# The first four graphs of a two-layer graph kernel: weight loads, weight turning, and the split of W1 rearranged

### What does this kernel compute?

```python
def layer0(x, adj, Wq, Wk, Wv, Wo, bo, gamma, beta):
    Q, K, V = x @ Wq, x @ Wk, x @ Wv
    sc = einsum('bld,bmd->blm', Q, K) / sqrt(256)
    sc = where(adj == 0, -inf, sc)
    sc = where(all(adj == 0, axis=-1, keepdims=True), 0.0, sc)
    out = softmax(sc) @ V
    return layer_norm(x + out @ Wo + bo, gamma, beta)

def layer1(adj, hid, W, b, gamma, beta):
    parts = []
    for j in (1, 2):
        mask = (adj == j).astype(float32)
        weight = mask / (mask.sum(-1, keepdims=True) + 1e-13)
        parts.append(weight @ hid)
    out = relu(concatenate(parts, -1) @ W + b) + hid
    return layer_norm(out, gamma, beta)
```

### What does the change do?

- ScalarE issues the loads of Wv and Wo directly behind that of Wk and no longer waits for Wq and Wk in between. SyncE's load of graph 0's adjacency comes after that wait in place of before it.
- Wq and Wk are turned one half (128 columns) at a time, alternately, each half into a bank of its own, four in all. VectorE copies the two halves of Wq, ScalarE those of Wk, and the product Wq Wk^T runs first over the first halves, then over the second. The filler transposes go from 8 and 4 to 6 and 6. Wv is turned into another bank.
- W1's high part (ScalarE) comes before graph 1's exponentials in place of after its value part. Its low part goes from VectorE (ahead of graph 3's scores) to GpSimd (between the bias additions of graphs 1 and 2), with semaphores of its own.
- VectorE makes the second half of graph 3's masks straight after the first, in place of after graph 3's attention residual.

```diff
+        wq_ps, wk_ps, wv_ps = (BS, BN0), (BN1, BZ1), BN0
...
             sp.dma_start(wq_s[:, :, :], Wq.rearrange("(c p) e -> p c e", p=P)).then_inc(qk_in, 16)
             load_blocks(0, 0)
+            sp.wait_ge(qk_in, 32)
             load_adj(0, 0)
-            sp.wait_ge(qk_in, 32)
             load_blocks(0, 1)
...
-            def turn_weight(w, ps):
-
-                for n in range(C):
-                    for e in range(C):
+            def turn_weight(w, ps, halves):
+
+                for e in halves:
+                    for n in range(C):
                         turned_w = ps[:, e * D:(e + 1) * D].rearrange("p (k j q) -> p j k q", k=C, q=Q)
                         mm = pe.transpose(turned_w[:, n * C:(n + 1) * C, :, :],
                                           w[:, n, e * P:(e + 1) * P], ident[:, :])
...
+            def query_weights(parts):
+
+                for e in range(C):
+                    pe.wait_ge(wqT_out, e + 1)
+                    pe.wait_ge(wkT_out, e + 1)
+                    for k in range(C):
+                        mm = pe.matmul(parts[k], wqT[:, e, k * P:(k + 1) * P], wkT[:, e, :],
+                                       start=(e == 0), stop=(e == C - 1))
+                        if e == C - 1:
+                            mm.then_inc(w_made, 1)
...
             pe.wait_ge(qk_in, 32)
-            turn_weight(wq_s, BS)
-            turn_weight(wk_s, BN0)
-            keep_busy(8)
-            pe.wait_ge(wT_out, 2)
-            weight_product(wqT, wkT, (BZ0[:, 0:D], BV[:, 0:D]))
+            for e in range(C):
+                turn_weight(wq_s, wq_ps[e], (e,))
+                turn_weight(wk_s, wk_ps[e], (e,))
+            keep_busy(6)
+            query_weights((BZ0[:, 0:D], BV[:, 0:D]))
             pe.wait_ge(vo_in, 32)
-            turn_weight(wv_s, BN1)
-            keep_busy(4)
+            turn_weight(wv_s, wv_ps, range(C))
+            keep_busy(6)
             pe.wait_ge(w_hi_set, C)
             query(0, 0)
...
             turn_prob(0, 3)
-            pe.wait_ge(w_ready, C + 2)
+            pe.wait_ge(w1_ready, 1)
             pe.wait_ge(nb_hi_set, C)
...
             act.dma_start(wk_s[:, :, :], Wk.rearrange("(c p) e -> p c e", p=P)).then_inc(qk_in, 16)
-            act.wait_ge(qk_in, 32)
             for w, s in ((Wv, wv_s), (Wo, wo_s)):
...
+            for e in range(C):
+                act.wait_ge(wT_made, 2 * e + 2)
+                act.activation(wkT[:, e, :], wk_ps[e][:, e * D:(e + 1) * D], ACT.Copy).then_inc(wkT_out, 1)
             x_hi(0, 0)
...
             x_hi(0, 2)
+            act.wait_ge(w1_in, 16)
+            act.activation(flat(w1_hi), flat(w1_s), ACT.Copy).then_inc(w1_hi_set, 1)
             exponentials(0, 1)
             value_hi(0, 1)
-            act.wait_ge(w1_in, 16)
-            act.activation(flat(w1_hi), flat(w1_s), ACT.Copy).then_inc(w_hi_set, 1)
             prob_hi(0, 1)
...
-            copy_turned(0, wqT, BS)
-            copy_turned(1, wkT, BN0)
+            for e in range(C):
+                dve.wait_ge(wT_made, 2 * e + 1)
+                dve.tensor_scalar(wqT[:, e, :], wq_ps[e][:, e * D:(e + 1) * D], -1.0, None, ALU.mult)\
+                   .then_inc(wqT_out, 1)
...
             attention_residual(0, 2, 1)
             attention_residual(0, 2, 0)
-            weight_lo(C + 1, flat(w1_lo), flat(w1_s), flat(w1_hi))
             score(0, 3, 0)
             score(0, 3, 1)
...
             masks(0, 3, 0)
+            masks(0, 3, 1)
             z_first(0, 0, 1)
             z_second(0, 0, 1)
...
             attention_residual(0, 3, 1)
             attention_residual(0, 3, 0)
-            masks(0, 3, 1)
...
             pool.wait_ge(bo_in, 16)
-            for g in range(3):
+            for g in range(2):
                 x_bias(0, g)
+            pool.wait_ge(w1_hi_set, 1)
+            pool.tensor_tensor(w1_lo[:, :, :], w1_s[:, :, :], w1_hi[:, :, :].bitcast(F32), ALU.subtract)\
+                .then_inc(w1_ready, 1)
+            x_bias(0, 2)
             statistics(0, 0, 0)
```

More of the change, by code:

```diff
@@ L121, in gnn_kernel @@
         qk_in, vo_in, w1_in = (sem(n) for n in ("qk_in", "vo_in", "w1_in"))
-        gamma_set = sem("gamma_set")
+        gamma_set, w1_hi_set, w1_ready = (sem(n) for n in ("gamma_set", "w1_hi_set", "w1_ready"))
         bo_in, b1_in, ln_in = sem("bo_in"), sem("b1_in"), [sem("ln0_in"), sem("ln1_in")]
@@ L130, in gnn_kernel @@
         zeros_set, ident_set, const_set = sem("zeros_set"), sem("ident_set"), sem("const_set")
-        wT_made, wT_out, w_made, w_hi_set, w_ready = (
-            sem(n) for n in ("wT_made", "wT_out", "w_made", "w_hi_set", "w_ready"))
+        wT_made, wqT_out, wkT_out, wvT_out, w_made, w_hi_set, w_ready = (
+            sem(n) for n in ("wT_made", "wqT_out", "wkT_out", "wvT_out", "w_made", "w_hi_set", "w_ready"))
         xT_made, q_made, v_made, s_made, z_made, pT_made, o_made, nb_made = (
@@ L438, in _ @@
             pe.wait_ge(qk_in, 32)
-            turn_weight(wq_s, BS)
-            turn_weight(wk_s, BN0)
-            keep_busy(8)
-            pe.wait_ge(wT_out, 2)
-            weight_product(wqT, wkT, (BZ0[:, 0:D], BV[:, 0:D]))
+            for e in range(C):
[3 more added lines that the diff above has]
+            query_weights((BZ0[:, 0:D], BV[:, 0:D]))
             pe.wait_ge(vo_in, 32)
-            turn_weight(wv_s, BN1)
-            keep_busy(4)
+            turn_weight(wv_s, wv_ps, range(C))
+            keep_busy(6)
             pe.wait_ge(w_hi_set, C)
             query(0, 0)
-            pe.wait_ge(wT_out, 3)
+            pe.wait_ge(wvT_out, 1)
             weight_product(wvT, wo_s, (BZ1[:, 0:D], BZ1[:, D:2 * D]))
@@ L698, in low @@
                 return dve.tensor_tensor(lo, full, hi.bitcast(F32), ALU.subtract)
[L700 to L706, removed]
             def weight_lo(n, lo, full, hi):
@@ L903, in _ @@
                 weight_lo(k, wqk_lo[:, k, :], bank_k[:, 0:D], wqk_hi[:, k, :])
-            copy_turned(2, wvT, BN1)
+            dve.wait_ge(wT_made, 2 * C + 1)
+            dve.tensor_copy(flat(wvT), wv_ps[:, :]).then_inc(wvT_out, 1)
             masks(0, 0, 0)
-            dve.wait_ge(wT_out, 2)
+            dve.wait_ge(wvT_out, 1)
             x_turned(0, 1)
```

### What does the profiler show before the change?

The page is one execution under the profiler, slowest core; times in us unless marked ns, Lnnn a source line. Parts: engine busy times, 40 slices in busy tenths (PEclk is TensorE's granted clock), DMA queues, the critical chain, the costliest instruction groups (busy, mean ns, idle before and its releaser), DMA issues.

```text
span 376.5 us, 10104 instructions
## 1 busy us (share of the span) xinstructions
PE 360.7 (96%) x2746; PEld 344.9 (92%) x2746; DVE 327.0 (87%) x1075; ACT 332.7 (88%) x834; POOL 310.6 (83%) x391
## 2 busy tenths in 40 slices
PE   7999998999999999999999999999999999999971
PEld 6898897999999999999999999999999999999961
DVE  2798887998988999898889988988998998889884
ACT  2579969999999999999999999999999999999972
POOL 0228799889988988899888889988898899989973
PEclk9999999999999999999999999999999999999998
DMA  7749526254455434444543444355444445532212
GB/s 185 220 120 164 124 64 163 82 139 116 112 139 139 112 105 118 125 107 130 139 126 109 106 125 125 106 139 139 109 120 106 125 103 134 140 85 57 56 33 82
DMA packets 98256, 44.51 MB, mean 118 GB/s; under 512 B 71360, under 2 KB 98240, under 8 KB 98240
## 3 DMA queue, kind: packets, MB, share of 16 engines
q1 hardware_dynamic: 97136, 43.28, 44.9%
q10 hardware_dynamic: 1104, 1.05, 0.9%
HBM read 27.53 MB, written 8.39 MB: 95 GB/s over the span
## 4 chain that ended last, share of the span: by engine, by line
PE 85%; POOL 4%; ACT 3%; DMA 2%; DVE 2%; issue 2%; POOLq 0%; ACTq 0%; DVEq 0%
PE bank L305 22%; PE bank L301 22%; PE bank L302 22%; PE bank L347 14%; PE bank L391 4%; DMA wq_s<-in_L_gnn_Wq_dram 1%; DMA wo_s<-in_L_gnn_Wo_dram 1%; ACT prob L545 1%; POOL rstd L1009 1%; POOL x_bo L1046 1%; POOL h_lo L1039 1%; ACT y L507 1%; DVE w_lo L698 1%; PE bank L326 0%; DVE z_a L739 0%
## 5 line engine op out<-in xcount | busy, mean ns | idle before, releaser
L507 ACT ACTIVATE y<-y,affine 128x256 f32<-128x256 f32 x124 | 67.8, 596 | 9.0 <-POOL affine L1015 7.4
L518 ACT ACTIVATE square<-y,ln_sum 128x256 f32<-128x256 f32 x124 | 61.7, 500 | 11.0 <-DVE y L767 10.9
L301 PE MATMUL bank<-w_lo,nb_hi 128*128 128x256 f32 x256 | 68.9, 291 | 1.4 <-ACT nb_hi L567 1.4
L302 PE MATMUL bank<-w_hi,nb_hi 128*128 128x256 f32 x256 | 66.2, 281 | 0.0
L1046 POOL TENSOR_TENSOR x_bo<-x_s,bo_r 128x512 f32<-128x512 f32 x32 | 41.5, 1296 | 21.1 <-DMA bo_r<-in_L_gnn_bo_dram 10.6
L305 PE MATMUL bank<-w_hi,nb_lo 128*128 128x256 f32 x256 | 51.7, 283 | 0.9 <-DVE nb_lo L698 0.9
L698 DVE TENSOR_TENSOR nb_lo<-bank,nb_hi 128x512 fp32r<-128x512 f32 x64 | 43.8, 688 | 8.4 <-ACT nb_hi L567 8.3
L301 PEld LDWEIGHTS bank<-w_lo,nb_hi 128*128 128x128 f32 x256 | 48.3, 189 | 2.2 <-ACT nb_hi L567 2.2
L1009 POOL TENSOR_TENSOR rstd<-var_eps,minus_half 128x2 f32<-128x2 f32 x64 | 44.9, 701 | 5.0
L302 PEld LDWEIGHTS bank<-w_hi,nb_hi 128*128 128x128 f32 x256 | 48.3, 189 | 0.0
L720 DVE TENSOR_SCALAR_CACHE_REDUCE mask_n<-adj_s 128x256 bf16<-128x256 int32 x128 | 48.1, 413 | 0.1
(11 more groups left out here) (129 smaller groups left out, 1240.0 us busy)
## 6 DMA issues: line engine op xcount, KB each, us to landing
x_blocks<-in_x_dram SPq DMA_DIRECT2D x128, 64.0 KB, 2.4
adj_s<-in_adj_dram SPq DMA_DIRECT2D x32, 256.0 KB, 2.8
x_s<-in_x_dram SPq DMA_DIRECT2D x32, 256.0 KB, 2.9
out_dram<-y SPq DMA_DIRECT2D x31, 256.0 KB, 2.2
mask_t<-mask_n SPq DMA_TRANSPOSE x64, 2.4
w_s<-in_L_gnn_W_dram SPq DMA_DIRECT2D x1, 512.0 KB, 5.5
wk_s<-in_L_gnn_Wk_dram ACTq DMA_DIRECT2D x1, 256.0 KB, 3.8
wq_s<-in_L_gnn_Wq_dram SPq DMA_DIRECT2D x1, 256.0 KB, 5.2
```

Of the source, the lines that this page charges most:

```text
L301: pe.matmul(dst, a_hi, b_lo, start=(n == 0), stop=False)
L302: pe.matmul(dst, a_hi, b_hi, start=False, stop=False)
L507: act.activation(y, y, ACT.Identity, bias=affine[:, g % 2, layer, 0, t:t + 1], scale=affine[:, g % 2, layer, 1, t:t + 1]).then_inc(norm_se ...
L518: act.activation(square[:, T * layer + t, :], (o_ps, z_ps)[layer][t][:, 0:D] if g == G - 1 else y[:, t, :], ACT.Square, scale=-float(D), b ...
```

### What were the times without the change?

| | |
|---|---|
| time, median of 3 | 378.32 us (377.98 to 378.83) |
| the profiled execution | 378.29 us, its span 376.5 us |
| TensorE matmul busy (PE) | 360.7 us, 96% |
| VectorE (DVE), ScalarE (ACT), GpSimd (POOL) busy | 87%, 88%, 83% |
| granted TensorE clock | 0.997 of full speed |
| chain of work that ended last | PE 85%, POOL 4%, ACT 3%, DMA 2%, DVE 2%, issue 2% |
| `w_s` (W1), 512 KB, from issue to landing | 5.5 us |
| `wk_s` and `wq_s`, 256 KB each | 3.8 us, 5.2 us |

### Did it help?

New time over old: 0.9968, so close to no change.

The changed kernel takes 377.55 us (median of 16 runs, 376.96 to 379.09) against 378.57 us (16 runs, 377.82 to 380.31) of the kernel before. The ratio is 0.9968 with a 95% interval of 0.9954 to 0.9981, so about 1.2 us less by the ratio and 1.0 by the medians. The profiled execution took 377.06 us with a span of 375.3 us, against 376.5 us of span before.

The account below looks back on a forecast made before the run. TensorE, full from 60 us, was taken as the bound, so only gains before that count. 378.3 less 0.8 us (start) and 0.8 us (W1) gives 376.7 us, range 375.5 to 377.9.

Parts of the forecast that it names:

- The frame: TensorE from 60 us: the end moves as its full stretch's start does; GpSimd's 42 to 57 us chain only passes shifts on.
- The start: First 12 us: product Wq Wk^T near 7.0 us, first query at about 10.2 to 10.6, gaining about 0.8 us.
- The allowance of 0.3 us for a later Wq: At the start: Wv and Wo share the DMA engines with Wq, so 0.3 us allowed for its later landing.
- the prediction's slower case: Wq and graph 0's blocks over 1 us later, masks delaying low parts 0.8 us: 379.2 us; slower by over 0.2%, chance 0.05.
- W1: Before graph 3's scores: low part off VectorE, free on GpSimd, gaining about 0.8 us for TensorE and GpSimd's chain.
- the gain for GpSimd: GpSimd's multiply beside W1's low part takes 2.26 us against about 1.29 for its like, so nearly 1 us is lost.
- The masks: Graph 3's second masks, 0.7 us moved ahead of the adding of W1's products: counted as nothing.

### Why was the prediction right in its range and too large in its gain?

**What caused the gain.** The early requests of Wv and Wo. Before, TensorE stood until Wo was there, requested at 6.4 us and landed at 10.5 us in the profiled execution, and the first query started at 11.3 to 11.4 us in three executions with the old requests, whether Wq had landed at 5.2 or 5.9 (in a fourth, in which TensorE ran at a slow pace, at 12.2). With Wv and Wo requested from 1.3 us on, and graph 0's adjacency behind them, Wo lands at 7.3 to 7.9 us and the query starts at 10.2 to 10.6 us in the four profiled executions of such kernels. From about 60 us to beyond 340 us TensorE is busy without a break, and this full stretch begins 47.8 to 48.0 us after the first query in all eight executions, so the shift of about 1 us reaches the end. With the requests, W1 and the masks as changed but Wq and Wk turned whole, the kernel ran at 0.9978 of the time before (0.9968 to 0.9988), and the changed kernel beside it at 0.9981.

**The frame, right.** The prediction said that the end moves by as much as the start of the full stretch and by nothing else. That start moved from 59.41 to 58.15 us, 1.26 us, and the span fell by 1.2 us. It also said that GpSimd's chain from 42 to 57 us passes on a shift of its start and no more. So it does: from GpSimd's low part of h to the last step of its statistics ahead of the stretch it is 14.4 us in both kernels, and from there to the stretch 2.89 us in all eight executions. What it did not count is scatter of the execution: in two of eight, one of them the changed kernel itself, a mask that a DMA turns came late near the end and cost 0.7 us.

**The start, forecast 0.8 us: right in size, partly for wrong reasons.** The profiles show 0.8 to 1.2 us. The prediction counted the turning by halves and the freeing from Wo together. The halves give nothing: alone they left the first query at 11.39 us behind Wo (ratio 1.0014, 0.9999 to 1.0028), and with them taken out of the changed kernel no loss was seen. Even where they bring the product Wq Wk^T forward, from about 7.6 to 6.9 us, graph 0's blocks then end the wait. The allowance of 0.3 us for a later Wq was not needed: with Wv and Wo beside it TensorE began to turn weights at 4.9 to 5.6 us, against 5.2 to 5.9 us with the old requests. That a loss and a gain which both failed to appear left the size right is luck.

What did come later are graph 0's blocks. The slowest of their four requests took 3.6 to 4.2 us from issue to landing with the old requests and 5.1 to 5.6 us with the new; VectorE turned them at 6.55 us in one execution with the old and waits for them until 7.9 to 8.4 us with the new. That part of the prediction's slower case (Wq and the blocks over 1 us later, and another 0.8 us for low parts held back by the moved masks) is true; the rest of it did not come. In two of the four executions the first query waited for what is made from them (8.01 to 10.24 us, 8.36 to 10.59 us, 2.23 us each), which stops the gain at about 1 us. The Trainium skill, "DMA: Bandwidth & Descriptors", section "Issuing engines are not separate DMA queues", says that requests of different issuing engines share the same DMA engines; the traces agree, with the later blocks. The total given for that slower case, 379.2 us, does not follow from its terms: over 1 us and 0.8 us on top of the forecast 376.7 us make about 378.5 us.

**W1, forecast 0.8 us: this is the step that failed.** Moved alone, W1's split gave a ratio of 0.9997 (0.9983 to 1.0011), and the full stretch came only 0.2 us nearer to the first query (47.83 instead of 48.00 us). The prediction took TensorE's rest of 0.76 us ahead of graph 3's turned probabilities as the price of the 2.22 us for which VectorE made W1's low part. But the rest ended on ScalarE's exponentials, and ScalarE works its program in order: a mask was running until 39.03 us, and the exponentials began at 39.12 us. With the stop gone they began 0.2 us earlier, right behind the mask, and TensorE still rested 0.57 us. The wait had two causes in parallel, and the one removed ended later than the other by 0.2 us only.

The second half of that step, the gain for GpSimd, went the same way. Its multiply did fall from 2.26 to 1.29 us. The next thing on its chain, the low part of h, waits for ScalarE's high part, which stands behind the turned probabilities: GpSimd's idle time in front of it grew from 0.91 to 1.68 us and took the gain. The Trainium skill, "SBUF — State Buffer", section "Who interferes with whom", says that a VectorE operation with two inputs in SBUF contends with a GpSimd operation that reads SBUF. The traces agree: the multiply took 2.26 us where W1's low part ran on VectorE for its first 1.1 us, 1.29 us without it.

**The masks, forecast nothing: right.** From first query to full stretch it is 47.83 us with W1 alone moved, and 47.83 to 47.92 us with W1 and the masks moved.

**The sum.** The forecast was 1.6 us, from start and W1 equally. The profiles show about 1 us and 0.2 us; the timed gain is 1.2 us in one comparison and 0.7 us in the other. The time of 377.55 us fell inside the range, which reached 1.2 us above the 376.7 us forecast, although the second term was four times too large. What stays open: the requests alone were timed at 0.3 us less (0.8 us less to 0.2 us more), below the 0.8 to 1.2 us of the profiled starts, and the profiled execution of that kernel was the fastest of its ten. That they make the gain rests on the starts in the traces and on the halves, the adjacency and W1 giving none that is clear of noise alone, not on their own time. Whether Wv and Wo at once would do without the moved adjacency was not tried; the moved adjacency without them gave nothing (1.0002, 0.9989 to 1.0015).

### What carries over to other kernels?

A wait names the engine that ended it, not the price of what that engine was doing: before a stop is booked as a gain, read what else stood in line just before the released instruction, here a mask that ended 0.1 us earlier, and book only what the released instruction can move before it meets that. At the head of a kernel, request everything that the first stage needs before any wait on a part of it; here this moved the first query by about 1 us, while work cut finer ahead of the last arrival gave nothing. Setting the same instants of each trace side by side separates a change of 0.2 us from an execution-to-execution scatter of 1 us.

### What did the runs show of the hardware that was not expected?

- The landing of the same first requests scatters. With the old order of requests TensorE began to turn weights at 5.20, 5.27 and 5.93 us in three executions.
- TensorE's pace in the first 12 us scatters too. The 14 fillers at the start took 3.25 us, 0.23 us each, in all eight executions. The eight turnings of Wq and Wk behind them ran at 0.12 to 0.13 us each from the first on in two, after rests of 1.16 and 0.87 us; in four they began slower, and in the repeated changed kernel, after a rest of 0.50 us, all eight took 0.22 us each. In one (the adjacency alone moved), after a rest of 0.82 us, the next eight fillers too took 1.91 us, 0.24 us each, and the product 2.51 instead of 1.99 us; the query came at 12.20 us. The profile grants the clock as 1.00, the 2.4 GHz level, throughout, so the rows do not show what slowed it.
- ScalarE's table load of 1.28 us stands behind its own DMA requests: at 6.2 to 6.9 us with the late requests of Wv and Wo, at 2.3 us with the early ones, where it costs nothing. With the halves alone it kept ScalarE from Wk's copies, and TensorE rested 0.95 us for them.
- A second source of scatter lies near the end: in two of the eight executions a mask turned by DMA came 0.8 to 1.0 us after ScalarE was ready for it, and the span grew by 0.7 us.
